# Moving the exponentials, the rectified product and the reciprocals within the steps of a software-pipelined attention block

## The chip, the cores and the metric

The kernel runs on one core of a Trainium2 chip. The metric is the device time of one execution in microseconds (us): 271.51 us, the median of three runs (271.04 to 272.25). In all profile lines PE is TensorE, PEld its weight loads, ACT is ScalarE, DVE is VectorE, POOL is GpSimd, SP is SyncE (it only issues DMAs), and an engine's name with a q is its queue.

## What is computed

There are 64 graphs of 128 nodes with 128 features, in float32. The first half of the kernel, the graph half, is a masked attention block over each graph; the second half routes every graph to two of eight experts of a feed-forward layer. Only the first half is touched here.

```python
# graph half (per graph: x is 128x128, mask is 128x128)
xn = layernorm(x)
v, q, k = relu(xn @ Wv + bv), relu(xn @ Wq + bq), relu(xn @ Wk + bk)
att = softmax((q @ k.T) * mask - 9e15 * (1 - mask), axis=2)
x = x + relu((att @ v) @ Wo + bo)
# expert half
xl = layernorm(x)
x = x + layernorm(xl + sum over the top 2 experts of w_e * (gelu(xl @ W1_e + b1_e) @ W2_e + b2_e)) * gamma + beta
```

## The kernel before

The 64 graphs are handled as 16 groups of four. One group fills one PSUM bank or one SBUF tile of 128x512 numbers. Each engine runs its own hand-written list of instructions: a function `step` is called for s = -3, -2, ... up to 20, and inside a step the engine works on several groups, each at another stage of the pipeline. Nothing but semaphores ties the engines' lists together; an engine that waits holds everything behind it in its list.

In step s the engines do, in this order:

- TensorE (lines 895 to 949): transposes of xn for group s (into bank_t); scores q times k for group s-1 (bank_s); v times Wo for group s-1 (bank_w); transposes of the probabilities of group s-2 (bank_p); transposes of xl of group s-4 (bank_t again; `transpose_xl`); the projections q and k of group s (bank_q, bank_k); the product of probabilities and v Wo for group s-2 (bank_y); the projection v of group s (bank_v).
- ScalarE (lines 498 to 536): copies xn's transposes to SBUF (`xnT`), copies the transposed probabilities of group s-2 (`probT`), keeps the transposes of xl of group s-4 (`keep_xlT`), rectifies q and k of group s, rectifies bank_y of group s-2 with the reciprocal row sums as scale (`relu_y`, in place in bank_y), rectifies v of group s, and takes the exponentials of group s-1 (`exponentials`, which also sums the rows into `den`).
- VectorE (lines 605 to 707): multiplies bank_s of group s-1 by the mask, takes the row maxima of group s-1 (`row_max`), adds bo to bank_w (`vw`), takes the reciprocals of the row sums of group s-2 (`rden`), aggregates the layer-norm statistics (`bn_aggr`, for the x of group s+2 and the attention output of group s-3 together), takes the statistics of x of group s+3 (`x_stats`), sums xl over nodes (`mean_sums`), and at the end adds bank_y of group s-2 to x (`graph_layer_out`) and takes the statistics of the sum.
- GpSimd (lines 398 to 418): normalises xn of group s+1, makes the additive mask of group s (`neg_mask`), turns the aggregated statistics of step s into factors (`norms`: variance, negative mean, a power), and normalises xl of group s-3 with them (`normalise`).
- SyncE (lines 275 to 304): loads x and the adjacency some groups ahead and stores each finished xl, all in one queue in order.

The waits that matter around the change: `exponentials(g)` needs the row maxima of g, the transposes of the probabilities of g-1 done, and the reciprocals of g-2. `relu_y(g)` needs bank_y of g and the reciprocals of g. TensorE's bank_y of group s-2 waits until the addition of the group before has read the bank (`x1_ready`). Its bank_p waits for the exponentials (`prob_ready`), its bank_w for v's ReLU (`v_ready`), its transposes of xl for GpSimd (`xl_ready`). The aggregations wait for the statistics that they read, and `norms` waits for the aggregations (`ln_mv_ready`).

The two waits ahead of the aggregations read:

```python
                if live(s + 2):
                    dve.wait_ge(stats1_done, s + 3)
                    wait(dve, xn_ready, s + 1)
                if live(s - 3):
                    dve.wait_ge(stats2_done, s - 2)
```

Of the kernel before, what the change touches and what calls it, by code (L numbers as in the profile page):

```python
# [27 lines left out]
G = 4  # L28
# [39 lines left out]
def build(nc, x, adj, Wv, bv, Wk, bk, Wq, bq, Wo, bo, Wr, br, W1, b1, W2, b2, gamma, beta, out):  # L68
# [12 lines left out]
    def chained(s):  # L81


        return live(s + 2) or live(s - 3)
# [1 line left out]
    def ln_columns(s):  # L86
        return 0 if live(s + 2) else G, 2 * G if live(s - 3) else G

    GUESSES = sum(chained(s) for s in range(-3, GROUPS + 5))

    bias2_dram = nc.dram_tensor("bias2_scratch", (GRAPHS, D), F32).ap()

# [1 line left out]
    with ctx:  # L94
# [366 lines left out]
        def _(act):  # L461
# [8 lines left out]
            def relu_of(dst, src, n, ready):  # L470
                nc.scalar.activation(dst[:, :], src[:, :], ACT.Relu,
                                     bias=bias_cols[:, n:n + 1]).then_inc(ready, 1)
# [25 lines left out]
            def step(i, c):  # L498
                s = 2 * i + c
                g = s  # L500
                if live(g):
                    act.wait_ge(xnT_in_psum, g + 1)
                    wait(act, v_in_psum, g)
                    nc.scalar.activation(xnT[:, :], b_t[:, :], ACT.Copy).then_inc(xnT_ready, 1)
                g = s - 2
                if live(g):
                    act.wait_ge(probT_in_psum, g + 1)
                    wait(act, y_in_psum, g)
                    nc.scalar.activation(probT[:, :], b_p[:, :], ACT.Copy).then_inc(probT_ready, 1)
                if is_last(s - 2, GROUPS):  # L510
                    relu_y(s - 2, c % 2)
                elif live(s - 4):
                    keep_xlT(s - 4)
                if is_last(s - 1, GROUPS):
                    exponentials(s - 1, (c + 1) % 2)
                g = s
                if live(g):
                    act.wait_ge(q_in_psum, g + 1)
                    if isinstance(g, int) and g == 0:
                        act.wait_ge(cols_ready, 1)  # L520
                    wait(act, scores_in_psum, g)
                    relu_of(qT, b_q, 0, q_ready)
                if live(g):
                    act.wait_ge(k_in_psum, g + 1)
                    relu_of(kT, b_k, 1, k_ready)
                if is_last(s - 2, GROUPS):
                    keep_xlT(s - 4)
                elif live(s - 2):
                    relu_y(s - 2, c % 2)
                g = s  # L530
                if live(g):
                    act.wait_ge(v_in_psum, g + 1)
                    wait(act, vw_in_psum, g)
                    relu_of(vT, b_v, 2, v_ready)
                if live(s - 1) and not is_last(s - 1, GROUPS):
                    exponentials(s - 1, (c + 1) % 2)

            run_steps(act, step, -2, 6, 12, GROUPS + 3)

# [56 lines left out]
        def _(dve):  # L596
# [8 lines left out]
            def step(i, c):  # L605
                s = 2 * i + c
                par, odd = c % 2, (c + 1) % 2

                def x_stats(js):
                    g = s + 3  # L610
                    if live(g):
                        for j in js:
                            op = nc.vector.bn_stats(stats[:, odd, j, :], graph(x_res, g * G + j))
                            if j == G - 1:
                                op.then_inc(stats1_done, 1)

                lo, hi = ln_columns(s)

                def mean_sums(g):
                    if is_last(g, GROUPS):
                        dve.wait_ge(mean_in_psum, 1)
                        nc.vector.tensor_copy(mean_sum[:, g * G:], b_w[:, 0:G]
                                              ).then_inc(mean_done, 1)
                    elif live(g):
                        dve.wait_ge(xlT_ready, g + 1)
                        nc.vector.tensor_reduce(mean_sum[:, bass.ds(g * G, G)],
                                                by_graph(group(xlT_res, g)),
                                                AX.X, ALU.add).then_inc(mean_done, 1)  # L630

                def row_max(g):

                    wait(dve, prob_ready, g)
                    dve.wait_ge(scores_masked, g + 1)
                    dve.wait_ge(neg_mask_ready, g + 1)
                    for j in range(G):
                        cut = slice(j * P, (j + 1) * P)
                        op = nc.vector.tensor_tensor_reduce(
                            score[:, cut], b_s[:, cut], neg_mask[:, g % 2, cut], -1.0, LARGEST,  # L640
                            ALU.add, ALU.min, neg_max[:, g % 2, j:j + 1])
                    op.then_inc(max_ready, 1)

                def graph_layer_out(g):
                    dve.wait_ge(rel_ready, g + 1)
                    nc.vector.tensor_tensor(group(x_res, g), group(x_res, g), b_y[:, :],  # L646
                                            ALU.add).then_inc(x1_ready, 1)
                    dve.wait_ge(x1_ready, g + 1)
                    for j in range(G):
                        op = nc.vector.bn_stats(stats[:, odd, G + j, :], graph(x_res, g * G + j))  # L650
                    op.then_inc(stats2_done, 1)

                draining = isinstance(s, int) and s >= GROUPS
                if isinstance(s, int) and s == -1:
                    bias_columns()
                g = s - 1
                if live(g):
                    dve.wait_ge(adj_in[odd], 16 * (i + (c - 1) // 2 + 1))
                    dve.wait_ge(scores_in_psum, g + 1)
                    nc.vector.tensor_tensor(b_s[:, :], b_s[:, :], adj_sb[:, odd, :],  # L660
                                            ALU.mult).then_inc(scores_masked, 1)
                    row_max(g)
                    wait(dve, y_in_psum, g - 1)
                    if isinstance(g, int) and g == 0:
                        dve.wait_ge(wo_in, 16 * 2)
                    dve.wait_ge(vw_in_psum, g + 1)
                    nc.vector.tensor_tensor(by_graph(vw[:, odd, :]), by_graph(b_w[:, :]),
                                            repeat(bo_bc[:, :], G), ALU.add).then_inc(vw_ready, 1)
                if live(s + 2):
                    dve.wait_ge(stats1_done, s + 3)  # L670
                    wait(dve, xn_ready, s + 1)
                if live(s - 3):
                    dve.wait_ge(stats2_done, s - 2)
                if chained(s):
                    wait(dve, xl_ready, s - 4)
                if live(s + 3):
                    dve.wait_ge(x_in[odd], 16 * (i + (c + 3) // 2 + 1))
                g = s - 2
                if live(g):
                    wait(dve, rel_ready, g - 1)  # L680
                    dve.wait_ge(prob_ready, g + 1)
                    nc.vector.reciprocal(rden[:, par, :], den[:, par, :]).then_inc(rden_ready, 1)
                if chained(s):
                    for j in range(lo, hi):
                        op = nc.vector.bn_aggr(mv[:, par, j, :], stats[:, par, j, :])  # L685
                    op.then_inc(ln_mv_ready, 1)
                g = s - 1
                x_stats(range(G))
                if not draining or is_last(s - 2, GROUPS):
                    mean_sums(s - 5)  # L690
                if is_last(s - 2, GROUPS):
                    graph_layer_out(s - 2)
                if is_last(s - 3, GROUPS):
                    g = s - 3
                    dve.wait_ge(ln_ready, s + 3)
                    dve.wait_ge(xlT_in_psum, g - 1)
                    dve.wait_ge(xl_saved[odd], 16 * (g // 2))
                    for j in range(G):
                        op = nc.vector.tensor_scalar(
                            xl[:, odd, j * D:(j + 1) * D], graph(x_res, g * G + j),  # L700
                            neg_mean[:, par, G + j:G + j + 1], rstd[:, par, G + j:G + j + 1],
                            ALU.add, ALU.mult)
                    op.then_inc(last_xl_ready, 1)
                if draining and not is_last(s - 2, GROUPS):
                    mean_sums(s - 5)
                if live(s - 2) and not is_last(s - 2, GROUPS):
                    graph_layer_out(s - 2)

            run_steps(dve, step, -3, 6, 12, GROUPS + 5)

# [372 lines left out]
```

## Time and profile before

| | |
|---|---|
| median of three runs | 271.51 us |
| profiled execution, its own time | 273.24 us |
| its span, first to last instruction | 271.4 us |
| mean granted TensorE clock | 0.96 of full speed |
| busy: PE, PEld | 250.2 us (92%), 214.7 us (79%) |
| busy: DVE, ACT, POOL | 205.4 us (76%), 178.4 us (66%), 162.4 us (60%) |
| DMAs of a group's adjacency and x, issue to landing | 3.0 us, 3.3 us |

The profile is of one execution. A timeline row gives the start, the duration, the engine, the line of the kernel, the operation, the tile written and the tiles read, the shapes and the number of merged instructions; in brackets stands how long the engine was idle before it and for whom it waited. Where a helper issues the work, the line is the helper's, so tiles tell more than lines: L890 is every product of four graphs, L882 every set of four transposes. Durations overlap on an engine, since an instruction may start before the one in front has drained; what an instruction occupies is read from start to start. The graph half runs to about 128 us, routing to about 142 us, the experts from there.

### The profile page before, as it was taken

What the parts mean: (1) busy time and instruction counts of PE and PEld (TensorE: products, weight loads), DVE (VectorE), ACT (ScalarE), POOL (GpSimd) and SP (SyncE); (2) the same over time, 40 slices, a digit from 0 to 9 for tenths busy, and PEclk for the clock granted to TensorE, in tenths of its full rate; (3) what the DMA queues carried; (4) which work ended last, traced back from release to release, by engine and by line L of the source; (5) the groups of instructions that cost most, each with busy time, mean ns of one, the idle gap of its engine ahead of it and who ended that gap; (6) DMA issues with size and microseconds to landing.
All of it is one profiled execution on the core that took longest, in us unless ns stands there. A gap on an engine that the chain in (4) does not pass through costs nothing.

```text
span 271.4 us, 6628 instructions
## 1 busy us (share of the span) xinstructions
PE 250.2 (92%) x1774; PEld 214.7 (79%) x1774; DVE 205.4 (76%) x883; ACT 178.4 (66%) x556; POOL 162.4 (60%) x280
## 2 busy tenths in 40 slices
PE   8599999999999999998869999999999999999960
PEld 6267766677667777767738999999999999999960
DVE  2345767888777776666661348999999999999996
ACT  1158888888888888877162666666666666666630
POOL 5877598888888888546400333445555555555542
PEclk9899999999999999999965899999999999999996
DMA  6632425242432221391203766677778676868112
GB/s 196 187 93 56 126 77 155 80 147 87 129 105 81 76 70 54 96 317 49 79 22 116 213 208 200 214 243 210 249 216 245 217 223 194 235 217 256 57 41 77
DMA packets 50314, 40.14 MB, mean 148 GB/s; under 512 B 3675, under 2 KB 45750, under 8 KB 50278
## 3 DMA queue, kind: packets, MB, share of 16 engines
q1 hardware_dynamic: 48128, 35.83, 41.7%
q10 hardware_dynamic: 2054, 3.68, 5.4%
q8 instruction: 16, 0.26, 0.4%
q0 software_dynamic: 96, 0.20, 0.2%
q14 instruction: 20, 0.16, 0.2%
HBM read 14.90 MB, written 4.23 MB: 70 GB/s over the span
## 4 chain that ended last, share of the span: by engine, by line
PE 66%; ACT 16%; issue 6%; DVE 5%; POOL 4%; DMA 1%; POOLq 0%; SPq 0%; ACTq 0%; DVEq 0%
ACT prob L479 10%; PE bank_q L1017 6%; PE bank_q L936 5%; PE bank_k L936 5%; PE bank_k L1017 5%; PE bank_p L1017 5%; PE bank_y L890 5%; PE bank_v L1028 5%; PE bank_s L1028 5%; PE bank_w L1028 5%; PE bank_y L1017 5%; PE bank_t L1028 5%; ACT bank_y L488 4%; PE bank_p L882 4%; PE bank_t L882 3%
## 5 line engine op out<-in xcount | busy, mean ns | idle before, releaser
L439 POOL TENSOR_SCALAR z_var<-mv 128x4 f32<-128x4 f32 (+1 forms) x17 | 3.3, 195 | 54.3 <-DVE mv L813 54.2
L820 DVE SCALAR_TENSOR_TENSOR xl_res<-xl_res,mv,gamma_bc 128x128 f32<-128x128 f32 x64 | 34.6, 543 | 0.0
L428 POOL TENSOR_TENSOR xl_res<-xl_res,b2bc 128x512 f32<-128x512 f32 x15 | 19.6, 1309 | 20.1 <-DMA b2bc<-bias_scratch 20.1
L646 DVE TENSOR_TENSOR x_res<-x_res,bank_y 128x512 f32<-128x512 f32 x16 | 11.0, 688 | 24.5 <-ACT bank_y L488 24.5
L395 POOL TENSOR_TENSOR rstd<-ln_var,neg_half 128x8 f32<-128x8 f32 (+1 forms) x21 | 28.3, 1349 | 0.0
L378 POOL TENSOR_SCALAR xn<-x_res,neg_mean,rstd 128x128 f32<-128x128 f32 x64 | 28.0, 455 | 0.5
L830 DVE SCALAR_TENSOR_TENSOR x_res<-xl_res,rstd,x_res 128x128 f32<-128x128 f32 x64 | 28.1, 477 | 0.0
L378 POOL TENSOR_SCALAR xl<-x_res,neg_mean,rstd 128x128 f32<-128x128 f32 x60 | 26.3, 453 | 1.6
L574 ACT ACTIVATE hT<-bank_k,w_pick 128x128 f32<-128x128 f32 x64 | 18.3, 368 | 13.1 <-PE bank_k L1017 13.1
L574 ACT ACTIVATE hT<-bank_q,w_pick 128x128 f32<-128x128 f32 x64 | 18.3, 369 | 11.9 <-PE bank_q L1017 11.9
L574 ACT ACTIVATE hT<-bank_y,w_pick 128x128 f32<-128x128 f32 x64 | 18.3, 369 | 10.5 <-PE bank_y L1017 10.5
L574 ACT ACTIVATE hT<-bank_p,w_pick 128x128 f32<-128x128 f32 x64 | 18.3, 369 | 10.2 <-PE bank_p L1017 10.2
L479 ACT ACTIVATE prob<-score,neg_max 128x128 f32<-128x128 f32 x64 | 25.0, 413 | 0.0
L890 PEld LDWEIGHTS bank_y<-vw,probT 128*128 128x128 f32 x128 | 16.6, 191 | 8.3 <-issue 6.7
L432 POOL TENSOR_TENSOR x_res<-x_res,beta_bc 128x512 f32<-128x512 f32 x16 | 21.1, 1319 | 0.0
L488 ACT ACTIVATE bank_y<-bank_y,rden 128x128 f32<-128x128 f32 x64 | 17.8, 342 | 4.3 <-PE bank_y L890 4.3
L390 POOL TENSOR_SCALAR ln_var<-mv 128x8 f32<-128x8 f32 (+1 forms) x21 | 4.2, 202 | 24.1 <-DVE mv L685 23.9
L1017 PE MATMUL bank_q<-xlT_res,w_pick 128*128 128x128 f32 x128 | 17.9, 285 | 0.4 <-ACT w_pick L562 0.4
L890 PE MATMUL bank_y<-vw,probT 128*128 128x128 f32 x128 | 17.0, 276 | 1.2 <-DVE x_res L646 0.9
L1017 PE MATMUL bank_k<-xlT_res,w_pick 128*128 128x128 f32 x128 | 17.9, 285 | 0.0
L808 DVE BATCH_NORM_STATS2 stats<-xl_res 128x6 f32<-128x128 f32 x64 | 17.9, 279 | 0.0
L1017 PE MATMUL bank_p<-xlT_res,w_pick 128*128 128x128 f32 x128 | 17.8, 284 | 0.0
(126 smaller groups left out, 695.8 us busy)
## 6 DMA issues: line engine op xcount, KB each, us to landing
w_pick<-w_sb SPq DMA_DIRECT2D x124, 129.0 KB, 2.5
x_res<-in_x SPq DMA_DIRECT2D x16, 256.0 KB, 3.3
adj_sb<-in_adj SPq DMA_DIRECT2D x16, 256.0 KB, 3.0
xl_res<-xl SPq DMA_DIRECT2D x16, 256.0 KB, 2.3
out<-x_res SPq DMA_DIRECT2D x15, 256.0 KB, 3.4
b2bc<-bias_scratch ACTq DMA_DIRECT2D x14, 256.0 KB, 3.5
w_sb<-in_L_ffn_W SPq DMA_DIRECT2D x1, 1024.0 KB, 5.9
b2bc<-bias_scratch SPq DMA_DIRECT2D x1, 256.0 KB, 3.5
```

The source lines that it names most:

```text
L378: op = nc.gpsimd.tensor_scalar(dst[:, j * D:(j + 1) * D], graph(x_res, g * G + j), neg_mean[:, par, at:at + 1], rstd[:, par, at:at + 1], A ...
L395: nc.gpsimd.tensor_tensor(rstd[:, par, lo:hi], ln_var[:, par, lo:hi], neg_half[:, lo:hi], ALU.pow).then_inc(ln_ready, 1)
L432: nc.gpsimd.tensor_tensor(by_graph(group(x_res, g)), by_graph(group(x_res, g)), repeat(beta_bc[:, :], G), ALU.add).then_inc(shifted, 1)
L479: last = nc.scalar.activation(prob[:, j * P:(j + 1) * P], score[:, j * P:(j + 1) * P], ACT.Exp, scale=-1.0, bias=neg_max[:, par, j:j + 1], ...
L488: last = nc.scalar.activation(b_y[:, j * D:(j + 1) * D], b_y[:, j * D:(j + 1) * D], ACT.Relu, scale=rden[:, par, j:j + 1])
L574: last = nc.scalar.activation(hT[:, j, at:at + P], h_banks[j][:, at:at + P], ACT.Gelu, bias=w1_pick[:, b % PICKS, k, FF + f:FF + f + 1])
L820: vec.scalar_tensor_tensor(graph(xl_res, b), graph(xl_res, b), mv[:, g % 2, j, 0:1], gamma_bc[:, :], ALU.subtract, ALU.mult).then_inc(z_sc ...
L830: vec.scalar_tensor_tensor(graph(x_res, b), graph(xl_res, b), rstd[:, g % 2, j:j + 1], graph(x_res, b), ALU.mult, ALU.add).then_inc(final_ ...
L890: op = nc.tensor.matmul(dst[:, cut], left[:, cut], right[:, cut] if right.shape[-1] == GD else right, start=True, stop=True)
L936: nc.tensor.matmul(dst[:, :], w[:, :], xnT[:, :], start=True, stop=True).then_inc(done, 1)
L1017: op = nc.tensor.matmul(h_banks[j][:, at:at + P], w1_pick[:, b % PICKS, k, f * P:(f + 1) * P], graph(xlT_res, b), start=True, stop=True)
L1028: op = nc.tensor.matmul(y_banks[j][:, k * D:(k + 1) * D], hT[:, j, (k * FC + f) * P:(k * FC + f + 1) * P], w2_sb[:, bass.ds(at[k] + f * D, ...
```

## The change

- ScalarE: the exponentials of group s-1 move from the end of the step to just behind the ReLU of k, in front of the ReLU of v. The rectified product `relu_y` moves from step s (group s-2) to the beginning of the next step (called there for group s-3), between the copies xnT and probT. The last two groups (from LATE = 14 on) keep the earlier step.
- VectorE: the addition of bank_y to x is split off as `layer_out`. It is done a step later (group s-3), between the row maxima and vw. The statistics of the sum (`out_stats`) follow vw. The statistics of x of group s+3 now stand in front of the aggregations. The reciprocals are of group s-1 instead of s-2 and go to the end of the step (`inverse_sums`). The last two groups keep the addition at the end of the earlier step.
- TensorE, GpSimd and SyncE are unchanged.

```diff
+    LATE = GROUPS - 2
...
@@ ScalarE
+                if live(s - 3) and s - 3 < LATE:
+                    relu_y(s - 3, (s - 3) % 2)
                 g = s - 2
                 if live(g):
                     act.wait_ge(probT_in_psum, g + 1)
...
+                if live(s - 1) and not is_last(s - 1, GROUPS):
+                    exponentials(s - 1, (c + 1) % 2)
                 if is_last(s - 2, GROUPS):
                     keep_xlT(s - 4)
-                elif live(s - 2):
-                    relu_y(s - 2, c % 2)
+                elif live(s - 2) and s - 2 >= LATE:
+                    relu_y(s - 2, s % 2)
                 g = s
                 if live(g):
                     act.wait_ge(v_in_psum, g + 1)
                     wait(act, vw_in_psum, g)
                     relu_of(vT, b_v, 2, v_ready)
-                if live(s - 1) and not is_last(s - 1, GROUPS):
-                    exponentials(s - 1, (c + 1) % 2)
@@ VectorE
-                def graph_layer_out(g):
+                def inverse_sums(g):
+                    wait(dve, rel_ready, g - 1)
+                    dve.wait_ge(prob_ready, g + 1)
+                    nc.vector.reciprocal(rden[:, g % 2, :], den[:, g % 2, :]
+                                         ).then_inc(rden_ready, 1)
+
+                def layer_out(g):
                     dve.wait_ge(rel_ready, g + 1)
                     nc.vector.tensor_tensor(group(x_res, g), group(x_res, g), b_y[:, :],
                                             ALU.add).then_inc(x1_ready, 1)
+
+                def out_stats(g):
                     dve.wait_ge(x1_ready, g + 1)
...
                     row_max(g)
+                early_out = live(s - 3) and s - 3 < LATE
+                if early_out:
+                    layer_out(s - 3)
+                if live(g):
                     wait(dve, y_in_psum, g - 1)
...
+                if early_out:
+                    dve.wait_ge(ln_mv_ready, s + 2)
+                    out_stats(s - 3)
+                if s >= 0 and live(s + 3):
+                    dve.wait_ge(ln_mv_ready, s + 2)
+                if live(s + 3):
+                    dve.wait_ge(x_in[odd], 16 * (i + (c + 3) // 2 + 1))
+                if s >= 0:
+                    x_stats(range(G))
                 if live(s + 2):
                     dve.wait_ge(stats1_done, s + 3)
...
-                g = s - 2
-                if live(g):
-                    wait(dve, rel_ready, g - 1)
-                    dve.wait_ge(prob_ready, g + 1)
-                    nc.vector.reciprocal(rden[:, par, :], den[:, par, :]).then_inc(rden_ready, 1)
-                if chained(s):
                     for j in range(lo, hi):
                         op = nc.vector.bn_aggr(mv[:, par, j, :], stats[:, par, j, :])
                     op.then_inc(ln_mv_ready, 1)
-                g = s - 1
-                x_stats(range(G))
+                if s < 0:
+                    x_stats(range(G))
                 if not draining or is_last(s - 2, GROUPS):
                     mean_sums(s - 5)
+                if live(s - 1):
+                    inverse_sums(s - 1)
...
-                if live(s - 2) and not is_last(s - 2, GROUPS):
-                    graph_layer_out(s - 2)
+                if live(s - 2) and s - 2 >= LATE and not is_last(s - 2, GROUPS):
+                    layer_out(s - 2)
+                    out_stats(s - 2)
```

## Rows read from the trace of the kernel before

**Rows 1.** The chain of waits, all of it; start, us, and what ran.
```profile
33.77 1.66 ACT prob L479 x8
...
83.80 1.66 ACT prob L479 x8
...
90.94 1.66 ACT prob L479 x8
...
119.53 1.66 ACT prob L479 x8
```
**Rows 2.** Timeline, TensorE's products and transposes over one step, 86 to 92 us.
```profile
86.08 0.63 PE L882 MATMUL bank_t<-ident,xl 128*128 128x128 f32 x4
...
86.55 1.02 PE L936 MATMUL bank_q<-xnT,wq_sb 128*128 128x512 f32 x2
...
87.41 1.02 PE L936 MATMUL bank_k<-xnT,wk_sb 128*128 128x512 f32 x2
...
88.27 1.05 PE L890 MATMUL bank_y<-vw,probT 128*128 128x128 f32 x8
...
89.16 1.02 PE L936 MATMUL bank_v<-xnT,wv_sb 128*128 128x512 f32 x2
...
90.02 0.60 PE L882 MATMUL bank_t<-ident,xn 128*128 128x128 f32 x4
...
90.45 1.06 PE L890 MATMUL bank_s<-kT,qT 128*128 128x128 f32 x8
...
91.35 1.06 PE L890 MATMUL bank_w<-wo_sb,vT 128*128 128x128 f32 x8
```
**Rows 3.** The same timeline, ScalarE from k's ReLU on.
```profile
88.47 0.69 ACT L471 ACTIVATE kT<-bank_k,bias_cols 128x512 f32<-128x512 f32 x1 [0.17 <-PE bank_k L936]
...
89.36 1.11 ACT L488 ACTIVATE bank_y<-bank_y,rden 128x128 f32<-128x128 f32 x4 [0.20 <-PE bank_y L890]
...
90.37 0.70 ACT L471 ACTIVATE vT<-bank_v,bias_cols 128x512 f32<-128x512 f32 x1
...
92.48 0.60 ACT L504 ACTIVATE xnT<-bank_t 128x512 f32<-128x512 f32 x1
```
**Rows 4.** The same timeline, VectorE from the output's statistics to the aggregations.
```profile
84.08 0.87 DVE L650 BATCH_NORM_STATS2 stats<-x_res 128x6 f32<-128x128 f32 x4
...
84.87 0.68 DVE L660 TENSOR_TENSOR bank_s<-bank_s,adj_sb 128x512 f32<-128x512 f32 x1
...
85.68 0.29 DVE L639 CUSTOM_DVE_ANT_0 score<-bank_s,neg_mask 128x128 f32<-128x128 f32 x1
...
86.53 0.69 DVE L667 TENSOR_TENSOR vw<-bank_w,bo_bc 128x512 f32<-128x512 f32 x1
...
87.14 0.17 DVE L682 RECIPROCAL rden<-den 128x4 f32<-128x4 f32 x1
87.22 0.61 DVE L685 BATCH_NORM_AGGREGATE mv<-stats 128x2 f32<-128x6 f32 x8
```
**Rows 5.** The same timeline, GpSimd's norms and the normalisation of xl.
```profile
87.92 0.20 POOL L390 TENSOR_SCALAR ln_var<-mv 128x8 f32<-128x8 f32 x1 [0.77 <-DVE mv L685]
...
90.11 1.75 POOL L378 TENSOR_SCALAR xl<-x_res,neg_mean,rstd 128x128 f32<-128x128 f32 x4
```
**Rows 6.** Timeline, 7 to 17 us: two places where an engine waited.
```profile
7.22 1.75 POOL L378 TENSOR_SCALAR xn<-x_res,neg_mean,rstd 128x128 f32<-128x128 f32 x4
...
9.12 0.63 PE L882 MATMUL bank_t<-ident,xn 128*128 128x128 f32 x4 [2.11 <-POOL xn L378]
...
15.25 1.06 PE L890 MATMUL bank_s<-kT,qT 128*128 128x128 f32 x8
...
16.41 0.70 DVE L660 TENSOR_TENSOR bank_s<-bank_s,adj_sb 128x512 f32<-128x512 f32 x1 [4.98 <-PE bank_s L890]
```
**Rows 7.** Stretches: start and end, us, PE busy, granted clock, DMA share, GB/s.
```profile
10.40:12.00 1.60, 1.56 (x3) 0.70 0.90 255
...
124.50:126.50 2.00, 1.06 (x8) 1.00 0.00 0
```

More of the change, by code:

```diff
@@ L87, in ln_columns @@
         return 0 if live(s + 2) else G, 2 * G if live(s - 3) else G
-    GUESSES = sum(chained(s) for s in range(-3, GROUPS + 5))
+    LATE = GROUPS - 2
     bias2_dram = nc.dram_tensor("bias2_scratch", (GRAPHS, D), F32).ap()
@@ L525, in step @@
                     relu_of(kT, b_k, 1, k_ready)
+                if live(s - 1) and not is_last(s - 1, GROUPS):
+                    exponentials(s - 1, (c + 1) % 2)
                 if is_last(s - 2, GROUPS):
                     keep_xlT(s - 4)
-                elif live(s - 2):
-                    relu_y(s - 2, c % 2)
+                elif live(s - 2) and s - 2 >= LATE:
+                    relu_y(s - 2, s % 2)
                 g = s
@@ L647, in graph_layer_out @@
                                             ALU.add).then_inc(x1_ready, 1)
+                def out_stats(g):
                     dve.wait_ge(x1_ready, g + 1)
                     for j in range(G):
-                        op = nc.vector.bn_stats(stats[:, odd, G + j, :], graph(x_res, g * G + j))
+                        op = nc.vector.bn_stats(stats[:, (g + 1) % 2, G + j, :],
+                                                graph(x_res, g * G + j))
                     op.then_inc(stats2_done, 1)
@@ L675, in step @@
                     wait(dve, xl_ready, s - 4)
-                if live(s + 3):
-                    dve.wait_ge(x_in[odd], 16 * (i + (c + 3) // 2 + 1))
-                g = s - 2
-                if live(g):
-                    wait(dve, rel_ready, g - 1)
-                    dve.wait_ge(prob_ready, g + 1)
-                    nc.vector.reciprocal(rden[:, par, :], den[:, par, :]).then_inc(rden_ready, 1)
-                if chained(s):
                     for j in range(lo, hi):
@@ L705, in step @@
                     mean_sums(s - 5)
-                if live(s - 2) and not is_last(s - 2, GROUPS):
-                    graph_layer_out(s - 2)
+                if live(s - 2) and s - 2 >= LATE and not is_last(s - 2, GROUPS):
+                    layer_out(s - 2)
+                    out_stats(s - 2)
             run_steps(dve, step, -3, 6, 12, GROUPS + 5)
```

## The prediction

> **What bounds the kernel now.** I call the PE's start on the transposes of xn for group s "step s". The change touches only the graph half, so I read that half alone: first the chain of waits, then the timeline of one step on each engine. The chain passes through the exponentials once a step, and from 33.77 to 119.53 us, twelve steps later, they come every 7.147 us [rows 1]. The length of that step is set by a ring: exponentials, bank_p, transposes of xl, q, k, y, then on ScalarE the rectified product (relu_y), v's ReLU, and the next exponentials [rows 1 to 3]. So relu_y and vT lie between PE's y and the exponentials, though the exponentials need neither.
>
> How much could go? PE back to back, start to start, is: transposes of xn 0.43, s 0.90, w 0.89 (taken as y's), bank_p 0.46 (between xn's 0.43 and xl's 0.47), xl 0.47, q 0.86, k 0.86, y 0.89, v 0.86 [rows 2]: 6.62 us. PE idles or starts late for only 0.53 us of a step. With 12 steady steps that is some 6 us, about the most that can be won.
>
> **The change on ScalarE.** No instruction is added or removed; all that moves is order, so every term is about who waits. Exponentials now follow kT directly. From k's start: kT starts 1.06 later [rows 2, 3], exponentials about 0.57 after that (as after vT [rows 1, 3]), and vT 1.54 after them (as xnT does now [rows 1, 3]). vT takes 0.70 and I give 0.05 for the handoff (kT started 0.04 after bank_k's end at 88.43): w can start 3.92 after k. PE itself needs 0.86 + 0.89 + 0.86 + 0.43 + 0.90 = 3.94 from k to that w. Thus vT's new place costs nothing, by 0.02 us; it is the next thing to be late. Probabilities are ready well before bank_p, so the old ring is gone.
>
> relu_y(s-3) now stands between xnT and probT. vT would start 0.56 into the step, xnT at 1.13, relu_y at about 1.7, done at 2.7 (1.01 from relu_y to vT [rows 3]); bank_p starts 2.22 into the step and its four transposes take some 0.6 (xl's took 0.63 [rows 2]), so it ends after 2.8. Hidden, by 0.1 us. Behind it are queued probT, xlT and qT.
>
> **The change on VectorE.** One step was: mask, row maxima, vw, reciprocals, 8 aggregations, x's statistics, means, then addition and its statistics. It becomes: mask, row maxima, addition (layer_out of group s-3), vw, that group's statistics, x's statistics, aggregations, means, reciprocals. In front of the aggregations come the addition, four output statistics and four x statistics, and the reciprocals leave. The mask can start as soon as bank_s is there, because the addition no longer stands before it: 1.16 us from bank_s's start [rows 6]; today it starts after the statistics at 84.08 [rows 4].
>
> From the mask's start M to GpSimd's first instruction: mask 0.81, row maxima 0.85, layer_out 0.61 and vw 0.61 (both a 128x512 addition of a PSUM bank, by vw to reciprocal), statistics 0.79 and again 0.79, aggregations 0.70 until GpSimd starts [rows 4, 5]: **5.16 us**. Today the same stretch is 0.81 + 0.85 + 0.69 + 0.70 = 3.05. GpSimd then needs 2.19 to the normalisation of xl [rows 5], whose group is the one that was just added. From a normalisation's start to the transposes that wait for it I take 1.90, from the first xn, for which PE waited [rows 6]. The instruction's own length of 1.75 with a handoff of 0.05 would be 1.80; that is the lower bound.
>
> The Trainium skill, "Perfetto Trace Analysis", section "GPSIMD Engine Instruction", says that a GpSimd span is not to be trusted and starts should be compared. By that rule 1.90 is the better term; by the span the forecast below would be 0.6 us lower.
>
> So xl(s-3) arrives M + 9.25, and M is 1.59 into step s: 10.84 after that step's start. PE wants it in step s+1, 6.62 + 2.68 = 9.30 after the start. It waits 1.5 us. That is **the new ring**, and it spans two steps: mask to txl 9.25, then on PE 0.47 + 0.86 + 0.86 + 0.89 + 0.86 + 0.43 = 4.37 to the next but one bank_s, 1.16 to its mask. Sum 14.78 us for two steps, against 2 x 7.147 = 14.29 now. Each two steps lose 0.49.
>
> **What else must hold.** The reciprocals wait for the exponentials of the same step, and behind them on VectorE is the next mask; exponentials end 1.06 + 0.57 + 1.66 = 3.29 after k, the mask can start 0.86 + 0.89 + 0.86 + 0.43 + 1.16 = 4.20 after k. Hidden, by 0.9 less 0.2 for the instruction. y(s-2) waits for layer_out(s-3): M + 1.66 + about 0.7, i.e. 3.95 into the step, y at 4.87. Hidden. The row maxima end over 2 us before the exponentials that use them. No DMA is issued by a moved step; but SP stores xl in order before the following adjacency and x loads, so these are held back with xl by up to 2 us. They are asked for more than a step ahead, so I cost that at nothing; were that cover gone, GpSimd's mask and the norms behind it would slip by as much.
>
> **The sum.** Steps 2 and 3 have no xl. In step 2, w(1) waits for a vT that now comes after the first exponentials; in step 3 PE runs dense at 6.15. These two about cancel (nearest rows: 0.57 for vT's place, 0.52 for the gap; bounds -0.6 to +0.6), so step 4 starts at 32.85 in both, 0.92 before the exponentials at 33.77 (as 90.02 before 90.94 [rows 1, 2]). Then M(3) = 26.70 + 1.59 = 28.29, first xl 37.54, step 5 at 37.54 + 3.94 = 41.48 (now 40.00). Odd steps carry the stall: step 13 at 41.48 + 4 x 14.78 = 100.60 (now 97.17, so +3.43). Step 6 starts 6.62 after step 5, and M(6) gives its xl just when step 7 wants it, so even steps don't add a second stall. In step 13 there is no x left to measure, which takes 0.79 out: step 15 at 114.59 (now 111.47, +3.12). In step 15 the shorter aggregation and power bring xl in time. Then bank_p(14) comes 2.68 + 0.47 + 0.86 + 1.06 + 0.57 + 1.54 + 0.75 + 0.89 = 8.82 after step 15's start, at 123.41; now it waits for exponentials ending at 119.53 + 1.66 = 121.19 plus 0.05. So **+2.2 us** there. What follows (last exponentials, y, drain, routing, experts) hangs on bank_p(14) in the same order and is carried as it is.
>
> On the profiled execution: span 271.4 becomes 273.6, with 1.84 around it 275.4 in place of 273.24. That execution lies 1.7 us above the median of 271.51; the change is the same for both, so I predict 271.5 + 2.2 = **273.7 us**.
>
> Each 0.1 us in the ring is worth 0.6 us (step 5, four pairs, the last). Lower ends: 1.80 for xl and 1.10 for bank_s to mask (its 1.06 and a handoff of 0.04) give 14.62, i.e. 272.7; 0.1 saved in VectorE's queue would make it 272.1. Above, both additions at their own 0.69 instead of 0.61 (+0.16) and a little more for engines in new company give 15.0, i.e. 275.0.
>
> **Rivals.** (1) *The rings tie.* If mask to xl is 0.3 to 0.5 shorter than my sum of starts, the ring is about 14.4 and the gain on ScalarE is just used up. Zero is at 14.78 - 2.2/6 = 14.42. It gives 271.0 to 272.0. For it: starts taken from separate places may overlap when they stand side by side. Against: all are start-to-start. Chance 0.18.
>
> (2) *Faster: xl is in time.* Should xl reach PE 1.5 us sooner than I count, the limit is PE's own 6.62: step 15 at 32.85 + 11 x 6.62 = 105.67, bank_p(14) at 114.49, 6.8 us earlier: 264.8. It wins over the kernel before from a ring under 14.42. For it: PE's visible wait is the one for the exponentials, and today xl has slack: it starts at 90.11, is there by 92.01, and PE takes it at about 93.23 (86.08 + 7.147 [rows 2, 5]), 1.2 us later. Against: GpSimd's norms start 5.05 into a step now (87.92 against 90.02 - 7.147) and 1.59 + 5.16 = 6.75 into it then, 1.7 later, while PE wants xl earlier. The Trainium skill, "Perfetto Trace Analysis", section "Optimization Strategies", advises to speed up whatever an idle matmul engine waits for; by that rule alone this rival would be the forecast. Chance 0.13.
>
> (3) *The clock.* A stall of 1.4 to 1.9 us in every second step could lower TensorE's granted clock from 2.4 to 1.2 GHz. After 2.1 us of idleness and more at the start it was 0.70 at 10.40 to 12.00; with 1.06 of 2.00 us busy at 124.50 it stayed at 1.00 [rows 7]. At the lower level PE's work takes twice its time, so if a third of one step in each of five pairs ran there it would cost 5 x 2.2 = 11 us: 284, and 276 for a fifth of that. Chance 0.09.
>
> **Numbers.** The forecast has 0.60, its own range 272.0 to 275.0. A measurement here tells a change from none at about 0.5%, 1.36 us. Slower by more: 0.52 of the forecast and rival 3, 0.61. Within: 0.08 of the forecast and 0.17 of rival 1, 0.25. Faster: rival 2 and 0.01 of rival 1, 0.14. For 8 in 10 the range takes in rival 1 and the forecast's bounds: 270.8 to 275.2.
>
> **What would show it.** Right: in the chain the exponentials give way to VectorE's statistics and GpSimd's norms and xl; PE waits before the transposes of xl for POOL, by about 1.4 us in every second step, and steps alternate near 6.6 and 8.1 us; bank_p waits for nothing. Wrong: steps all equal, no wait for xl, exponentials still in the chain, or waits of PE for vT beyond 0.1 us. Wrong most likely in the mask-to-xl sum or in the first steps.

## The result

| | kernel before | changed kernel |
|---|---|---|
| median of four runs | 271.27 us | 273.80 us |
| ratio to before, 95% interval | | 1.0093, 1.0059 to 1.0127 |
| profiled execution, its span | 273.24, 271.4 us | 273.50, 271.7 us |
| busy: PE, DVE, ACT, POOL | 250.2, 205.4, 178.4, 162.4 us | 248.0, 206.0, 176.5, 161.8 us |
| two steps, mean from step 7 to 13 | 14.29 us | 14.69 us |

The change costs 2.5 us (1.6 to 3.4 by the interval). The two profiled spans differ by only 0.3 us, and one thing has to be known to read them: in the execution profiled of before, TensorE's granted clock fell to its lower level while the first q, k and v ran ([rows 7] has a mean of 0.70; from 11.5 to 14.0 us it was 0.50), and in that of the changed kernel it didn't. The stretch that answers to the first of rows 7, and two steps later on (start and end, us, PE busy, granted clock, DMA share, GB/s), changed kernel:

```profile
10.40:12.00 1.60, 1.60 (x4) 1.00 0.94 279
...
40.00:54.70 14.70, 13.49 (x87) 1.00 0.36 109
```

So step 2 starts at 19.61 us in the one and at 17.75 in the other, a difference of 1.9 us that goes with the clock and not with the change. Runs further down show it on both sides: one made from the kernel before had 1.00 in that stretch and step 2 at 17.63 (x's statistics in front), two made from the changed kernel had 0.67 and 0.66 and step 2 at 20.22 and 20.21 (means in front, xl behind k). I compare from there on. The starts of the steps (transposes of xn, read from the timelines):

| | step 2 | 4 | 5 | 6 | 7 | 8 | 9 | 11 | 13 | 15 | bank_p(14) |
|---|---|---|---|---|---|---|---|---|---|---|---|
| before | 19.61 | 32.84 | 39.99 | 47.14 | 54.28 | 61.43 | 68.58 | 82.87 | 97.16 | 111.46 | 121.24 |
| changed | 17.75 | 31.04 | 39.55 | 46.18 | 54.24 | 61.26 | 68.94 | 83.63 | 98.32 | 112.54 | 121.47 |

bank_p(14) are the transposes of the probabilities of group 14. From step 4 to bank_p(14) it is 88.40 us before and 90.43 after: 2.03 us more, within the interval of the medians' 2.5.

**What bounds it now.** Where the chain had the exponentials once a step [rows 1], it now runs, over two steps, through VectorE, GpSimd and TensorE, and no longer through ScalarE. Chain of waits of the changed kernel, 83 to 100 us (start, us, what ran):

```profile
84.23 0.91 PE bank_s L911 x8
...
85.23 0.71 DVE bank_s L672
...
86.99 0.60 DVE x_res L655
...
88.11 0.86 DVE stats L661 x4
...
89.13 0.61 DVE stats L616 x3
89.75 0.55 DVE mv L702 x8
...
90.86 1.60 POOL rstd L396
...
93.00 1.31 POOL xl L379 x3
...
94.36 0.66 PE bank_t L903 x4
95.02 0.86 PE bank_q L957 x2
...
98.92 0.91 PE bank_s L911 x8
...
99.92 0.71 DVE bank_s L672
```

Read it downwards: the mask, the addition, two groups of statistics, the aggregations, the power and xl on GpSimd, and only then PE's transposes of xl, which stand in front of q. From mask to mask it is 14.69 us, and PE has gone through two steps. The whole chain, in the profile page's shares of the span by engine, the kernel before and then the changed one:

```profile
PE 66%; ACT 16%; issue 6%; DVE 5%; POOL 4%; DMA 1%; POOLq 0%; SPq 0%; ACTq 0%; DVEq 0%
PE 61%; DVE 15%; POOL 13%; issue 5%; ACT 2%; DMA 1%; POOLq 1%; DVEq 0%; SPq 0%; ACTq 0%
```

Who waited for whom from 40 to 112 us (us in total, times, longest): first one line of the kernel before, then the changed kernel:

```profile
PE bank_p L882 <- ACT prob L479: 2.5, 10, 0.2
```

```profile
DVE rden L650 <- ACT prob L480: 10.4, 10, 2.6
POOL ln_var L391 <- DVE mv L702: 9.7, 10, 1.9
DVE bank_s L672 <- PE bank_s L911: 6.9, 10, 1.0
PEld bank_t L903 <- POOL xl L379: 6.8, 9, 1.4
...
PE bank_t L903 <- POOL xl L379: 4.7, 9, 1.2
```

PE no longer waits for the exponentials. It waits for xl, nine times. VectorE waits 10.4 us with its reciprocals for the exponentials, which looks worse and costs nothing, as one of the runs below shows. GpSimd waits for VectorE alone; no DMA is among the waits.

The rows that answer to rows 2, 4 and 5, timeline of the changed kernel, 84 to 95 us:

```profile
84.07 1.06 PE L911 MATMUL bank_s<-kT,qT 128*128 128x128 f32 x8
...
84.20 0.67 ACT L472 ACTIVATE vT<-bank_v,bias_cols 128x512 f32<-128x512 f32 x1
...
84.92 0.97 PEld L911 LDWEIGHTS bank_w<-wo_sb,vT 128*128 128x128 f32 x8
...
84.96 1.12 PE L911 MATMUL bank_w<-wo_sb,vT 128*128 128x128 f32 x8
...
85.23 0.70 DVE L672 TENSOR_TENSOR bank_s<-bank_s,adj_sb 128x512 f32<-128x512 f32 x1 [0.65 <-PE bank_s L911]
...
86.68 0.66 PE L903 MATMUL bank_t<-ident,xl 128*128 128x128 f32 x4 [0.16 <-POOL xl L379]
...
90.38 0.20 POOL L391 TENSOR_SCALAR ln_var<-mv 128x8 f32<-128x8 f32 x1 [1.34 <-DVE mv L702]
...
92.57 1.74 POOL L379 TENSOR_SCALAR xl<-x_res,neg_mean,rstd 128x128 f32<-128x128 f32 x4
...
94.36 0.66 PE L903 MATMUL bank_t<-ident,xl 128*128 128x128 f32 x4 [0.83 <-POOL xl L379]
```

Mask to GpSimd 5.15 us, on to xl 2.19, on to PE 1.79, bank_s to mask 1.16. The product bank_w still starts 0.89 after bank_s, but its weight load starts only at 84.92, 0.05 after v's ReLU ends, and 0.04 ahead of the product where it was 0.11 ahead before (84.09 for the product at 84.20). bank_w then takes 0.96 (84.96 to bank_p's 85.92), and 0.90 behind the first v (14.28 to 15.18). So v's ReLU, in its new place, costs PE 0.06 in a step; this lies ahead of PE's wait for xl, so it is not in the ring.

### The profile page after: what moved, and what is told of

Same layout as the page of the kernel before. It is cut to its first block, busy times and chain, and to the rows that moved or that the text cites. A ratio compares the mean times of both kernels' runs of the same rounds, so it can differ in the third digit from the quotient of the medians.

```text
span 271.7 us, 6652 instructions
## 1 busy us (share of the span) xinstructions
PE 248.0 (91%) x1774; PEld 215.2 (79%) x1774; DVE 206.0 (76%) x883; ACT 176.5 (65%) x556; POOL 161.8 (60%) x280
## 4 chain that ended last, share of the span: by engine, by line
PE 61%; DVE 15%; POOL 13%; issue 5%; ACT 2%; DMA 1%; POOLq 1%; DVEq 0%; SPq 0%; ACTq 0%
PE bank_q L1038 6%; PE bank_k L1038 5%; PE bank_p L1038 5%; PE bank_v L1049 5%; POOL rstd L396 5%; PE bank_s L1049 5%; PE bank_w L1049 5%; PE bank_y L1038 5%; PE bank_t L1049 5%; POOL xl L379 5%; PE bank_q L957 3%; PE bank_k L957 3%; PE bank_t L903 3%; PE bank_s L911 3%; PE bank_v L957 3%
## 5 line engine op out<-in xcount | busy, mean ns | idle before, releaser
L577 ACT ACTIVATE hT<-bank_q,w_pick 128x128 f32<-128x128 f32 x64 | 18.3, 368 | 12.0 <-PE bank_q L1038 12.0
L577 ACT ACTIVATE hT<-bank_p,w_pick 128x128 f32<-128x128 f32 x64 | 18.3, 368 | 10.3 <-PE bank_p L1038 10.3
L672 DVE TENSOR_TENSOR bank_s<-bank_s,adj_sb 128x512 f32<-128x512 f32 x16 | 11.2, 698 | 12.5 <-PE bank_s L911 12.5
L911 PE MATMUL bank_w<-wo_sb,vT 128*128 128x128 f32 x128 | 18.0, 283 | 0.9 <-ACT vT L472 0.9
```

Source lines behind the costliest of these rows:

```text
L577: last = nc.scalar.activation(hT[:, j, at:at + P], h_banks[j][:, at:at + P], ACT.Gelu, bias=w1_pick[:, b % PICKS, k, FF + f:FF + f + 1])
L911: op = nc.tensor.matmul(dst[:, cut], left[:, cut], right[:, cut] if right.shape[-1] == GD else right, start=True, stop=True)
```

## Experiments

The theory: two steps take as long as the ring mask - VectorE's queue up to the aggregations - norms - xl - transposes of xl - PE's rest of the step and next bank_s - mask. The main rival: the loss lies in ScalarE's new order (relu_y ahead of probT, v's ReLU late). The runs shorten and lengthen the ring at different engines and try parts of the change alone. The table gives each run's pair of steps, from its timeline, from step 7 on and away from the end; the texts written ahead, which round the changed kernel's 14.69 to 14.70, and the readings follow.

| run | ring should be | pair of steps | time, us | ratio to before (95%) |
|---|---|---|---|---|
| changed kernel | 14.78 | 14.69 | 273.80 | 1.0093 (1.0059 to 1.0127) |
| x's statistics behind | 13.92 | 14.25 | 271.50 | 0.9988 (0.9962 to 1.0014) |
| means in front | 15.25 to 15.36 | 15.30 | 276.77 | 1.0181 (1.0153 to 1.0208) |
| reciprocals back | 14.78 | 14.76 | 273.71 | 1.0080 (1.0054 to 1.0106) |
| xl behind q | 13.84 | 13.84 | 268.60 | 0.9881 (0.9865 to 0.9898) |
| xl behind q, statistics behind | 13.06, PE's 13.24 | 13.40 to 13.60 | 266.05 | 0.9804 (0.9785 to 0.9822) |
| the same, wait between | 13.15, PE's 13.24 | 13.28 | 265.04 | 0.9764 (0.9731 to 0.9797) |
| xl behind k | 12.98, PE and v's ReLU 13.4 | 13.36 | 266.21 | 0.9789 (0.9754 to 0.9824) |
| before + exponentials alone | 15.2 | 15.31 | 279.13 | 1.0284 (1.0255 to 1.0313) |
| before + x's statistics in front | 14.29 | 14.29 | 271.26 | 0.9983 (0.9963 to 1.0003) |

**x's statistics behind the aggregations again.**

```diff
-                if s >= 0 and live(s + 3):
-                    dve.wait_ge(ln_mv_ready, s + 2)
...
-                if s >= 0:
-                    x_stats(range(G))
...
                         op = nc.vector.bn_aggr(mv[:, par, j, :], stats[:, par, j, :])
                     op.then_inc(ln_mv_ready, 1)
-                if s < 0:
-                    x_stats(range(G))
+                x_stats(range(G))
```

> The changed kernel with one part undone: x's statistics stand behind the aggregations again. Ring theory (mask, VectorE's queue, GpSimd's norms, xl, PE's transposes of xl, two steps): the four statistics, 0.78 us, leave the ring, so two steps take 14.70 - 0.78 = 13.92 us; against the changed kernel 6 x 0.78 = 4.7 us less, 269 us, about 2.3 under the kernel before, with PE still waiting for xl. Rival theory, the loss comes from ScalarE's new order (relu_y ahead of probT, v's ReLU late for bank_w): xl is not what counts, the time stays at 273 to 274.

It gains 2.3 us against the changed kernel's median (2.8 by the two ratios to before), where I had written 4.7. The pair is 14.25 (one is 14.46), not 13.92. Its timeline, 75 to 81 us, shows where the rest is:

```profile
75.94 0.70 DVE L672 TENSOR_TENSOR bank_s<-bank_s,adj_sb 128x512 f32<-128x512 f32 x1 [0.65 <-PE bank_s L906]
...
78.81 0.87 DVE L661 BATCH_NORM_STATS2 stats<-x_res 128x6 f32<-128x128 f32 x4
...
79.91 0.64 DVE L698 BATCH_NORM_AGGREGATE mv<-stats 128x2 f32<-128x6 f32 x8 [0.23 <-DVE stats L661]
...
80.64 0.20 POOL L391 TENSOR_SCALAR ln_var<-mv 128x8 f32<-128x8 f32 x1 [0.37 <-DVE mv L698]
```

The aggregations wait for VectorE's own last statistic: 1.10 us from the statistics' start where four statistics take 0.79 when something else follows. x's statistics had covered that. Mask to GpSimd is 4.70 instead of 5.15, and 14.69 - 0.45 = 14.24. The theory stands; my price for the edit was gross, not net: six times 0.45 is 2.7 us. The rival expected no change.

**The ring made longer.**

```diff
+                if not draining:
+                    mean_sums(s - 5)
                 if live(s + 2):
                     dve.wait_ge(stats1_done, s + 3)
...
-                if not draining or is_last(s - 2, GROUPS):
+                if is_last(s - 2, GROUPS):
                     mean_sums(s - 5)
```

> The changed kernel with the ring made longer: the means of xl (one reduction of 128x512, 0.55 to 0.66 us) stand in front of the aggregations instead of behind. Ring theory: two steps take 15.25 to 15.36 us, six times 0.55 to 0.66 on top: 277 to 278 us. Rival theory (ScalarE's order): VectorE has room behind the aggregations and in front of them alike, no change, 273 to 274.

Two steps of it, PE's transposes of xn in its timeline, 79 to 95 us:

```profile
79.67 0.60 PE L905 MATMUL bank_t<-ident,xn 128*128 128x128 f32 x4
...
94.98 0.60 PE L905 MATMUL bank_t<-ident,xn 128*128 128x128 f32 x4
```

The pair grows by 0.61, the time by 3.0 us against the changed kernel's median (by the two ratios to before 0.9%, 2.4 us; I expected 3.3 to 4). Six times the term was too much: step 4 to 5 takes 8.52, as in the changed kernel, since no means stand in that ring yet, and from step 4 to bank_p(14) the trace has 2.78 us more. VectorE did no more work, and ScalarE's order is untouched, so the rival falls.

**The transposes of xl one place later on PE.** Nothing on VectorE or GpSimd is touched.

```diff
-                if live(s - 4) and not is_last(s - 4, GROUPS) and not is_last(s - 2, GROUPS):
-                    transpose_xl(s - 4)
+                def xl_turn():
+                    if live(s - 4) and not is_last(s - 4, GROUPS) and not is_last(s - 2, GROUPS):
+                        transpose_xl(s - 4)
...
                 project(wq_sb, b_q, q_in_psum, q_ready)
+                xl_turn()
                 project(wk_sb, b_k, k_in_psum, k_ready)
...
@@ ScalarE
-                elif live(s - 4):
+                elif live(s - 4) and not live(s):
                     keep_xlT(s - 4)
...
                     relu_of(qT, b_q, 0, q_ready)
+                    if live(s - 4):
+                        keep_xlT(s - 4)
```

> The changed kernel, with PE's transposes of xl one place later, behind q's projection, and ScalarE's copy of them behind q's ReLU. Nothing on VectorE or GpSimd is touched. Ring theory: q's 0.86 leaves the part of the ring that lies on PE, two steps take 14.70 - 0.86 = 13.84 us, 6 x 0.86 = 5.2 us less than the changed kernel, 268.6 us. If the loss lay in VectorE's queue as such (its own length) and not in the ring through PE, no change: 273 to 274.

Two steps of it, timeline, 73 to 88 us:

```profile
73.67 0.60 PE L905 MATMUL bank_t<-ident,xn 128*128 128x128 f32 x4
...
87.52 0.60 PE L905 MATMUL bank_t<-ident,xn 128*128 128x128 f32 x4
```

13.84 and 268.6, both as written. This is the sharpest of the runs: it cuts the ring on another engine than the one that was slowed down, and the pair follows to 0.01 us. It also shows that the changed order of ScalarE and VectorE is worth something once PE asks for xl later.

**Both cuts**, the two edits above in one kernel.

> Both cuts at once: x's statistics behind the aggregations and the transposes of xl behind q. Ring theory: 14.70 - 0.78 - 0.86 = 13.06 us for two steps, less than PE's own 2 x 6.62 = 13.24, so PE becomes the bound, steps of 6.62 to 6.70 us, and 5.3 to 5.8 us over eleven steps and 0.9 in the drain are won against the kernel before: 265 us. If something else limits (v's ReLU for bank_w by more than the 0.05 I count, GpSimd's 6.4 us a step), steps stay above 6.8 and the time above 267.

The ring's 13.06 lacked the 0.31 that the first of these runs had just shown; with it 13.37, and 13.40 is the shortest pair measured (others up to 13.60). Above PE's own 13.24, so xl still counts a little.

**The wait for the output's statistics between the two groups of aggregations**, on top of both cuts:

```diff
-                if live(s - 3):
-                    dve.wait_ge(stats2_done, s - 2)
                 if chained(s):
                     wait(dve, xl_ready, s - 4)
                     for j in range(lo, hi):
+                        if j == max(lo, G) and live(s - 3):
+                            dve.wait_ge(stats2_done, s - 2)
                         op = nc.vector.bn_aggr(mv[:, par, j, :], stats[:, par, j, :])
```

> Statistics behind, transposes of xl behind q, and the wait for the output's statistics moved from ahead of all eight aggregations to between x's four and the output's four. In the two runs with the statistics behind, VectorE idled 0.23 us there for its own last statistic, and two steps took 13.40 us. If that idle time is the whole rest of the ring above PE's work, x's four aggregations (0.27) fill it, the ring falls to about 13.15, PE's own 13.24 bounds, steps of 6.62 to 6.70: 1 to 1.5 us under the run without this edit, 264.5 to 265. If PE's modelled 6.62 can't be reached or v's ReLU holds bank_w, no change, 266.

x's four aggregations now run while the last statistic of the output drains. Ten steps of 6.64 us in a row, and the chain, 60 to 76 us, is TensorE alone:

```profile
67.60 0.86 PE bank_q L955 x2
68.46 0.44 PE bank_t L900 x4
68.90 0.86 PE bank_k L955 x2
69.76 0.89 PE bank_y L908 x8
70.65 0.86 PE bank_v L955 x2
71.51 0.44 PE bank_t L900 x4
71.95 0.89 PE bank_s L908 x8
72.84 0.96 PE bank_w L908 x8
73.80 0.44 PE bank_p L900 x4
```

6.64 against the 6.62 that I had added up from the kernel before. In the time, the 1.0 us against the run with both cuts alone is no wider than the intervals; it is the steps that show it. At 265.04 us (ratio 0.9764, 0.9731 to 0.9797) this version beats both kernels, by 6.4 and about 8.8 us.

**The transposes of xl two places later**, VectorE as in the changed kernel:

```diff
                 project(wk_sb, b_k, k_in_psum, k_ready)
+                xl_turn()
...
                     relu_of(kT, b_k, 1, k_ready)
+                    if live(s - 4):
+                        keep_xlT(s - 4)
```

> The changed kernel with VectorE as it is, and the transposes of xl two places later on PE, behind k (ScalarE's copy behind k's ReLU, in front of the exponentials). Ring theory: 14.70 - 2 x 0.86 = 12.98 for two steps, under PE's 13.24, so xl stops counting. Then the next thing late: v's ReLU comes 1.06 + 0.57 + 0.55 + 1.54 + 0.75 = 4.47 after k's start, while PE is at bank_w 4.41 after it: 0.06 late, steps of about 6.7 us, 265 to 266. If xl's lateness had not been the cause, the time stays near the 268.6 of the run with one place.

Steps of 6.68, the chain on PE alone, and in it bank_w lasts longest (chain of waits, 74 to 90 us):

```profile
80.85 0.89 PE bank_s L913 x8
81.75 1.00 PE bank_w L913 x8
82.75 0.44 PE bank_p L905 x4
```

1.00 where it took 0.96 in the version above and 0.90 behind the first v of the changed kernel: v's ReLU is 0.04 later than there and 0.10 late in all. Its end at 81.54 and the start of bank_w's weight load at 81.59 show it; the waits name no wait of PE for it. The profiled execution has the lower clock of rows 7 at its start (0.66) and is the longest of the four, 266.80 us.

**The exponentials alone, in the kernel before.** ScalarE: k's ReLU, exponentials, relu_y(s-2), v's ReLU; VectorE as before.

```diff
+                if live(s - 1) and not is_last(s - 1, GROUPS):
+                    exponentials(s - 1, (c + 1) % 2)
                 if is_last(s - 2, GROUPS):
                     keep_xlT(s - 4)
                 elif live(s - 2):
                     relu_y(s - 2, c % 2)
...
                     relu_of(vT, b_v, 2, v_ready)
-                if live(s - 1) and not is_last(s - 1, GROUPS):
-                    exponentials(s - 1, (c + 1) % 2)
```

> The kernel before with one part of the change alone: the exponentials in front of v's ReLU, and the rectified product still in the same step, now between the two. VectorE as before. My account of ScalarE: vT then starts 1.06 + 0.57 + 1.54 + 1.02 after k's start, and PE's bank_w can start 4.94 after k where PE needs 3.94, so bank_w waits 1.0 us in each step for v's ReLU, steps take 7.6 us and the time is 277 us. The rival, that only the exponentials' end counts: bank_p no longer waits, steps get shorter by up to 0.5 us, 266 to 270.

Steps of 7.65. The wait stands where it was expected, at bank_w for v's ReLU (timeline, 70 to 80 us):

```profile
71.93 0.69 ACT L471 ACTIVATE vT<-bank_v,bias_cols 128x512 f32<-128x512 f32 x1
...
72.67 1.16 PE L890 MATMUL bank_w<-wo_sb,vT 128*128 128x128 f32 x8 [0.82 <-ACT vT L471]
```

The time is 279.1, 2 us more than I wrote, because the steps at both ends lengthen as well: step 2 to 4 takes 14.31 instead of 13.23, and bank_p(14) comes 10.97 after step 15's start instead of 9.78. So moving the exponentials without relu_y loses. And when relu_y goes a step later, the addition, its statistics and the aggregations have to follow it, since each reads what the one in front of it wrote. That is how xl came to be late.

**x's statistics in front, in the kernel before.**

```diff
+                if s >= 0 and live(s + 3):
+                    dve.wait_ge(ln_mv_ready, s + 2)
+                    dve.wait_ge(x_in[odd], 16 * (i + (c + 3) // 2 + 1))
+                if s >= 0:
+                    x_stats(range(G))
                 if live(s + 2):
                     dve.wait_ge(stats1_done, s + 3)
...
-                x_stats(range(G))
+                if s < 0:
+                    x_stats(range(G))
```

> The kernel before with one part of the change alone: x's statistics in front of the aggregations. xl gets to PE 0.77 us later, and had 1.2 us of slack: the ring theory expects no change, 271.3 within 0.5%, and no wait of PE for xl. If the slack is not what the rows say (xl's true arrival later than 1.9 us after its start) or VectorE's order costs in another way, it is slower by up to 0.77 per two steps, 5 us.

No change, 14.29 and 271.26. The same edit costs nothing where xl has 1.2 us of slack [rows 2, 5]. Its waits from 40 to 110 us still name the old ring:

```profile
PE bank_p L887 <- ACT prob L479: 2.4, 10, 0.2
```

**The reciprocals back in their old place.**

```diff
+                if live(s - 2):
+                    inverse_sums(s - 2)
                 if chained(s):
                     wait(dve, xl_ready, s - 4)
...
-                if live(s - 1):
-                    inverse_sums(s - 1)
```

> The changed kernel with the third part undone: the reciprocals, of group s-2, in front of the aggregations as before, nothing at the end of VectorE's step. Ring theory: 0.08 us more in the ring, 0.5 us in all, 274.3. If the reciprocals at the end, which hold VectorE until the exponentials end, had delayed the masks, this kernel would be faster than the changed one by up to 1 us per step, 262 to 272.

The pair is 14.76, 0.07 more, as the 0.08 wanted; in the time that can't be told from the changed kernel. VectorE's long waits with its reciprocals are gone, and masks wait in their place (18.3 us for bank_s). Idle time off the ring moved from one instruction to another.

## Why the prediction held, point by point

**The old ring and ScalarE.** Right, but for one term. bank_p waits for nothing, PE's waits for the exponentials are gone. v's ReLU was to be hidden by 0.02 us and is late by 0.06: I had asked for vT when the product starts, and the weight load that reads it comes 0.11 earlier. Here that cost nothing, because it is not in the ring; in the two runs whose chain is TensorE alone (wait between, xl behind k) it is part of the step.

**The new ring.** Right, 14.69 for 14.78. By terms, predicted and measured: mask to GpSimd 5.16, 5.15; norms 2.19, 2.19; transposes of xl to the next bank_s 4.37, 4.40 (94.36 to 98.76); bank_s to mask 1.16, 1.16; xl to PE 1.90, 1.79. The last is the one that was off. I had taken it from the first xn [rows 6]; in steady steps the instruction's 1.74 and a handoff of 0.05 hold, my lower bound. The Trainium skill, "Perfetto Trace Analysis", section "GPSIMD Engine Instruction", advises against such spans and for the start-to-start spacing of consecutive instructions. Here both give the same: the span is 1.74, and on GpSimd the next instruction, xn, starts 1.72 after xl (94.29). I had applied the rule to a start on GpSimd and a start on TensorE, which is another thing.

**The walk.** Step 2 to step 4 takes 13.23 before and 13.29 after (predicted: the same). Step 4 to 5 8.51 (predicted 8.63). Steps 6 and 7 take 8.06 and 7.02: I had 8.16 and 6.62, and from then on the stall is shared, 7.0 and 7.7, instead of falling on every second step. The pair is not changed by that. In step 6 the mask starts 1.54 us after bank_s instead of 1.16 (48.16 after 46.62), which moves the even steps back by 0.38. The same lateness stands at that mask in the runs with the means in front and with xl behind q or k; with the reciprocals back it stands one instruction later (the row maxima start 1.21 after the mask in place of 0.83). That speaks for a place in VectorE's list and against bank_s. What it is, the waits don't show, and it was not tried. So of the signs that I had named, steps near 6.6 and 8.1 came only as steps 5 and 6, and PE's waits for xl are nine of 0.15 to 1.2 us instead of one of about 1.4 in every second step.

**The end.** Step 13 to 15 takes 14.22 where I had 13.99, for the reason that the first experiment found: with no x left to measure, the aggregations wait for the last statistic (0.20 us idle at 103.87), so the step saves 0.47 and not 0.79. The drain gave back 0.85 of a predicted 0.95: bank_p(14) 8.93 after step 15's start (8.82). In all 2.03 us for 2.17. That it came so close is in part luck: the first stall and the four pairs lost 0.47 less than I had counted, step 13 to 15 and the drain 0.34 more.

**Covers.** layer_out came in time for y, relu_y for probT; adjacency and x, held back in SP's queue, held nobody up: GpSimd waits for VectorE only.

**Rivals.** Tying rings: mask to the transposes of xl took 9.13 of the 9.25 that I had added up, not the 0.3 to 0.5 less that this rival wanted. xl in time: not in this kernel, but the two runs that take xl out of the limit (wait between, xl behind k) come to steps of 6.64 and 6.68, near PE's 6.62, as that rival's price said: 265 and 266 for 264.8. The clock: with stalls of 0.2 to 1.2 us PE's granted clock stayed at 1.00 (full level) in the whole stretch from 40 to 98.8 us. What longer stalls would do here, no run shows.

## What to carry to other kernels

In a software pipeline like this one the period is the longest ring divided by the number of steps that it spans; before moving work off one ring, add up the ring that it lands on, start to start, across all engines and steps. An engine that waits a lot is no sign either way: the reciprocals' 10 us were free, and of the 0.79 us of x's statistics, on an engine busy three quarters of the time, 0.45 were not. And when a moved piece makes an input late, ask whether its consumer can take it later: moving the four transposes of xl behind one projection turned a loss of 0.9% into a gain of 1.2%.

## What I had not expected of the hardware

Removing an instruction between a producer and its consumer on the same engine did not shorten the queue by its length here: VectorE's four statistics took 0.79 us up to the next independent instruction and 1.10 up to an aggregation that reads them. In this kernel 0.31 of x's statistics' 0.79 us were free filling. And the first products of a kernel can run at either clock level from one execution to the next: the stretch from 10.4 to 12.0 us had a mean of 0.70 in one profile and 1.00 in another whose program is the same there on TensorE, worth 1.9 us by step 2.
